# Attention stacks put together in DRAM, and the third layer's maxima taken in two halves, in a four-layer transformer kernel

## The edit

The parts of Q and K are stored to DRAM in the order of the stack, repeated as often as the stack holds them: per item 3 stores of Q and 3 of K in the second layer, 6 and 6 in the third. Each stack is then loaded whole: one load for Q; one for K in the second layer, two in the third. Before, it was one store of Q and one of K per item, and then 6 loads of Q, with 3 loads of K in the second layer and 12 in the third. The third layer's maxima go in two halves of the heads (0 to 3 with 8 to 11, then 4 to 7 with 12 to 15), and its tiles are taken in that order. The matmuls wait for the last load of the K stack. `MERGE` is another string. The diff, with the string and unchanged lines cut:

```diff
--- before.py
+++ after.py
...
 MERGE = (
-    "12ala3cl2clc2lc3l3clcl2c2lcl2clcl4cl2cl3cl2clc2lclcb3cbcjc3j2c2bcbcbjcjcjcjcj2c4j3c3jcbcb6cb4c3jcjcj"
...
-    "ihihcichchci2ci2ci2ci6c")
+    "12aca2lcl2c2lcl2c2l3clcl2c2lcl2clcl4cl2cl3cl2clclc2lcb3cb2cjb2cjcbjbcjbj2cj2c2j2c5j2cbc3jcb2cb3cbcjc"
...
+    "ih3cich2ci2ci2cici5c")
...
         HV = {1: [arena[:, 7424 + 160 * k:7584 + 160 * k].rearrange("p (t g r) -> p t g r", t=4, g=8) for k in range(NBUF)],
               2: [res[:, 576 * k:576 * k + 576].rearrange("p (t g r) -> p t g r", t=4, g=16) for k in range(NBUF)]}
         HDR = {lay: {k: [nc.dram_tensor(f"scr{lay}{k}{b}", (3, r, T), BF16, kind="Internal").ap() for b in range(NB)]
-                     for k, r in (("q", P), ("k", P), ("m0", 16), ("m1", 16))} for lay in HB}
+                     for k, r in (("m0", HG[lay] // 2), ("m1", HG[lay] // 2))} for lay in HB}
+        STACK = {lay: {k: [nc.dram_tensor(f"stack{lay}{k}{b}", (96 * 8, T), BF16, kind="Internal").ap() for b in range(NB)] for k in "qk"}
+                 for lay in HB}
 
         def kof(lay, h):
             return h % 8 // 4 * 4 + h // 8 if lay == 1 else h
+
+        def quad(n):
+            return (0, 2, 1, 3)[n]
 
         def tile_of(lay, n):
             if lay == 1:
                 hf, r = n // 4, n % 4
                 return [(8 * j + 4 * hf + r, 2 * j + hf) for j in range(4)]
-            return [(4 * n + j, 4 * n + j) for j in range(4)]
+            return [(4 * quad(n) + j, 4 * quad(n) + j) for j in range(4)]
 
         def tops_of(lay):
             if lay == 2:
-                return [((g, t, 0),) for g in range(16) for t in range(4)]
+                return [((4 * quad(n) + j, t, 0),) for n in range(4) for j in range(4) for t in range(4)]
             todo = []
             for g in (0, 8, 16, 24, 4, 12, 20, 28):
                 todo += [((g + j, t, 0),) for t in (3, 2) for j in range(4)]
...
                 todo.append(tuple((g + j, 0, j * P) for j in range(4)))
             return todo
 
-        def halves_of(lay):
-            return 2 if lay == 1 else 1
-
         def place(lay, h):
-            return 16 * (h % 8 // 4) + 4 * (h // 8) + h % 4 if lay == 1 else h
+            return HG[lay] // 2 * (h % 8 // 4) + 4 * (h // 8) + h % 4
 
         def windows(i):
             return i // 2, i % 2
...
                     pe.wait_ge(*p_sba.at(3, 7))
                     pe.wait_ge(*xadd.at("wo", 3, 1))
                     pe.wait_ge(*s_exp.at(3, 7, 1))
-                pe.wait_ge(*stack_in[b].at(lay))
+                pe.wait_ge(*stack_in[b].at(lay, "k", lay - 1))
                 i, bank = b % NBUF, maxb(lay, b, n)(*u)
                 for h, t, o in tops_of(lay)[n]:
                     k = (t + 1) * P if CAUSAL[lay] else T
...
                 m.then_inc(*mx_mm.up(lay, b, n))
 
             def mxT(lay, b, hf):
-                u, n = ("mxT", lay, b, hf), halves_of(lay)
-                for w in misc.free(*u):
-                    pe.wait_ge(*w)
-                pe.wait_ge(*mx_v.at(lay, b, (hf + 1) * len(tops_of(lay)) // n - 1))
+                u, g = ("mxT", lay, b, hf), HG[lay] // 2
+                for w in misc.free(*u):
+                    pe.wait_ge(*w)
+                pe.wait_ge(*mx_v.at(lay, b, (hf + 1) * len(tops_of(lay)) // 2 - 1))
                 v = mxr(lay, b)
-                tr4(misc(*u), lambda t: v[:, t, 16 * hf:16 * hf + 16], n=16).then_inc(*mxT_tr.up(lay, b, hf))
-                if hf == n - 1:
+                tr4(misc(*u), lambda t: v[:, t, g * hf:g * hf + g], n=g).then_inc(*mxT_tr.up(lay, b, hf))
+                if hf:
                     mxr.give((lay, b), mxT_tr.now())
 
             def ex(lay, b, s, j):
...
                     pe.wait_ge(*s_exp.at(3, 7, 1))
                 for w in scoreb.free(*u):
                     pe.wait_ge(*w)
-                pe.wait_ge(*stack_in[b].at(lay))
-                pe.wait_ge(*max_in[n // 4 if lay == 1 else 0][b].at(lay))
+                pe.wait_ge(*stack_in[b].at(lay, "k", lay - 1))
+                pe.wait_ge(*max_in[n // (4 if lay == 1 else 2)][b].at(lay))
                 g, _ = tile_of(lay, n)[j]
                 q0_, bank, causal = kb * P if CAUSAL[lay] else 0, scoreb(*u), CAUSAL[lay]
                 m = mm(bank[:, 0:T - q0_], HK[lay][i][0:HR[lay], kof(lay, g), kb * P:(kb + 1) * P],
...
                 maxb(lay, b, n).give(("mx", lay, b, n), mx_v.now())
 
             def mxT(lay, b, hf):
-                ng = tF("ng", lay, b, hf)
+                ng, g = tF("ng", lay, b, hf), HG[lay] // 2
                 for w in tF.free("ng", lay, b, hf):
                     dv.wait_ge(*w)
                 dv.wait_ge(*mxT_tr.at(lay, b, hf))
-                dv.tensor_scalar(ng[0:16], misc("mxT", lay, b, hf)[0:16, :], -1.0, None, ALU.mult).then_inc(*ng_done.up(lay, b, hf))
+                dv.tensor_scalar(ng[0:g], misc("mxT", lay, b, hf)[0:g, :], -1.0, None, ALU.mult).then_inc(*ng_done.up(lay, b, hf))
                 misc.give(("mxT", lay, b, hf), ng_done.now())
 
             def tail(lay, b, n):
...
                     if n == 0:
                         for w in ytok.free(lay, b):
                             dv.wait_ge(*w)
-                    dst = ytok(lay, b).rearrange("p t (n j i) -> p t n j i", n=4, i=8)[:, :, n, :, :]
+                    dst = ytok(lay, b).rearrange("p t (n j i) -> p t n j i", n=4, i=8)[:, :, quad(n), :, :]
                 dv.wait_ge(*vstep.now())
                 a = dv.tensor_tensor(dst, v[:, :, :, 0:D], s.unsqueeze(3).to_broadcast([P, 4, 4, D]), ALU.mult)
                 a.then_inc(*y_tok.up(lay, b, n))
...
                 tF.give(("hq", 2, b, n), part_done.now())
 
             def mxT(lay, b, hf):
-                u = lay, b, hf
+                u, g = (lay, b, hf), HG[lay] // 2
                 ng = tF("ng", *u)
                 for w in mpart.free(*u) + tF.free("hm", *u):
                     po.wait_ge(*w)
                 po.wait_ge(*ng_done.at(*u))
-                halves(ng[0:16], mpart(*u), tF("hm", *u), 16).then_inc(*part_done.up(lay, b, 2 + hf))
+                halves(ng[0:g], mpart(*u), tF("hm", *u), g).then_inc(*part_done.up(lay, b, 2 + hf))
                 tF.give(("ng", *u), part_done.now())
                 tF.give(("hm", *u), part_done.now())
 
...
                 sy.dma_start(HK[lay][i][96:HR[lay], :, :], d[f"kone{lay}"].bitcast(BF16)).then_inc(*kone_in[i].up(lay))
 
             def stack(lay, b):
-                i, dr, D = b % NBUF, HDR[lay], HD[lay]
+                i = b % NBUF
+                qd, kd, qp, kp = STACK[lay]["q"][b], STACK[lay]["k"][b], qpart(lay, b), kpart(lay, b)
+                nj = lay
+                each = P // nj
+                todo = [(j, part, n, r) for j in range(nj) for part, n, r in ((0, 3, 0), (1, 2, 3), (2, 1, 5))]
                 sy.wait_ge(*part_done.at(lay, b, 0))
-                sy.dma_start(dr["q"][b].rearrange("s r c -> r s c"), qpart(lay, b)).then_inc(*part_q[b].up(lay))
+                for j, part, n, r in todo:
+                    rows = qd.rearrange("(j m p) c -> j p m c", j=nj, p=each)[j]
+                    sy.dma_start(rows[:, r:r + n, :], qp[each * j:each * j + each, part:part + 1, :].to_broadcast([each, n, T])) \
+                        .then_inc(*part_q[b].up(lay, j, part))
                 qpart.give((lay, b), part_q[b].now())
                 sy.wait_ge(*part_done.at(lay, b, 1))
-                sy.dma_start(dr["k"][b].rearrange("s r c -> r s c"), kpart(lay, b)).then_inc(*part_k[b].up(lay))
+                for j, part, n, r in todo:
+                    rows = kd.rearrange("(j m p) c -> j p m c", j=nj, p=each)[j]
+                    sy.dma_start(rows[:, r:r + n, :], kp[each * j:each * j + each, 0:n, :]).then_inc(*part_k[b].up(lay, j, part))
                 kpart.give((lay, b), part_k[b].now())
                 if b >= NBUF:
                     sy.wait_ge(*pv_mm.at(lay, b - NBUF, 31 if lay == 1 else 15))
...
                         sy.wait_ge(*pv_mm.at(1, 2 if i == 1 else 3, 31))
                     if i == 2:
                         sy.wait_ge(*bd_mm.at(1, NBLK - 1))
-                sy.wait_ge(*part_q[b].at(lay))
-                sy.wait_ge(*part_k[b].at(lay))
-                r0 = 0
-                for part, n in ((0, 3), (1, 2), (2, 1)):
-                    qs = dr["q"][b][part].rearrange("(r g) c -> r g c", g=8)
-                    for k in range(n):
-                        r = r0 + 16 * k
-                        sy.dma_start(HQ[lay][i][r:r + 16], qs).then_inc(*stack_in[b].up(lay))
-                    ks = dr["k"][b][0:n].rearrange("s (r g) c -> (s r) g c", g=8)
-                    if lay == 1:
-                        sy.dma_start(HK[lay][i][r0:r0 + 16 * n], ks).then_inc(*stack_in[b].up(lay))
-                    else:
-                        for k in range(n):
-                            for j in range(2):
-                                r = r0 + 16 * k + D * j
```

(44 more changed lines are left out.)

## What the kernel has to compute

```python
x = x + _L1_attn_ref(xn, ...) + _L1_ffn_ref(xn, ...)     # second layer; the ffn is a mixture of 8 experts, 2 per token
x = x + _L2_attn_ref(xn, ...) + _L2_ffn_ref(xn, ...)     # third layer

# _L1_attn_ref: 16 heads of 8, split in two halves of 4 (so 32 score matrices), causal
q1, q2 = (q[..., :half], q[..., half:]); k1, k2 = (k[..., :half], k[..., half:])
a1 = _causal_attn(q1, k1, v1, scale, mask)
a2 = _causal_attn(q2, k2, v2, scale, mask)
y = concatenate([a1 - lp * a2, a1 + lp * a2], axis=-1)

# _L2_attn_ref: 16 heads of 8, not causal
scores = einsum('bhqd,bhkd->bhqk', Q, K) / sqrt(Hd)
out = einsum('bhqk,bhkd->bhqd', softmax(scores, axis=-1), V)
```

## The kernel as it stood

| | before |
|---|---|
| median of 3 runs | 1451.83 us (1448.66 to 1654.98) |
| the profiled execution, its own time | 1452.64 us |
| its span in the profile | 1450.8 us |
| TensorE (PE) busy | 1246.6 us (86%) |
| VectorE (DVE) busy | 901.1 us (62%) |
| ScalarE (ACT) busy | 695.4 us (48%) |
| GpSimd (POOL) busy | 320.6 us (22%) |
| mean granted TensorE clock | 0.918 of full speed |
| DMA | 86.11 MB in 65403 packets |

### One profiled run, no edit

How to read it: one execution, slowest core, us unless ns; L and a number is a source line. 1 busy time by engine, 2 the same in 40 slices (tenths; PEclk the granted TensorE clock), 3 DMA queues, 4 the chain that set the end, 5 groups by cost and what they waited for, 6 DMA issues and landing times.

```text
span 1450.8 us, 23631 instructions
## 1 busy us (share of the span) xinstructions
PE 1246.6 (86%) x9139; PEld 732.0 (50%) x9158; DVE 901.1 (62%) x1859; ACT 695.4 (48%) x1680; POOL 320.6 (22%) x329
## 2 busy tenths in 40 slices
PE   7858588999887685699999998937978989999999
PEld 4435256666555463366676666613533322333565
DVE  4798253455556466577677676615567777885476
ACT  3454146867544320245545544514545556576731
POOL 2331630000225104542111202152223222101000
PEclk9989769999998785799999999958989999999999
DMA  8000213422003100233533354210213032100000
GB/s 241 24 1 1 81 37 88 131 88 64 16 18 68 27 4 29 95 70 104 129 96 97 99 138 125 92 48 15 50 23 69 14 58 49 20 1 29 1 8 22
DMA packets 65403, 86.11 MB, mean 59 GB/s; under 512 B 9950, under 2 KB 49630, under 8 KB 63678
## 3 DMA queue, kind: packets, MB, share of 16 engines
q1 hardware_dynamic: 61196, 76.21, 20.1%
q0 software_dynamic: 4096, 8.40, 2.0%
HBM read 62.10 MB, written 22.48 MB: 58 GB/s over the span
## 4 chain that ended last, share of the span: by engine, by line
PE 62%; issue 11%; DVE 9%; DMA 6%; another core or an unknown queue 5%; ACT 2%; SPq 2%; POOL 1%; ACTq 0%; DVEq 0%; POOLq 0%
PE psB L426 29%; PE psA L426 26%; PE psB L430 4%; DMA arena<-scr2k 2%; PE psA L430 2%; DVE mx L1456 2%; ACT pbuf L1789 1%; DMA arena<-slots_x 1%; SPq L2032 1%; DMA wA<-in_moe 1%; DVE st L1164 1%; SPq L2040 1%; DMA arena<-scr1k 1%; DVE arena L1084 0%
## 5 line engine op out<-in xcount | busy, mean ns | idle before, releaser
L1789 ACT ACTIVATE pbuf<-psA 128x512 f32<-128x512 f32 (+3 forms) x768 | 349.9, 489 | 304.8 <-PE psA L426 248.9
L1456 DVE TENSOR_REDUCE mx<-psA 128x1 f32<-128x512 f32 (+3 forms) x520 | 326.5, 660 | 147.2 <-PE psA L426 112.9
L426 PE MATMUL psA<-arena 64*64 64x128 f32 (+7 forms) x1504 | 202.0, 298 | 39.6 <-issue 14.2
L426 PEld LDWEIGHTS psA<-arena 64*64 64x64 f32 (+3 forms) x1504 | 112.8, 136 | 116.2 <-issue 59.2
L1703 ACT ACTIVATE pbuf<-psA,st,rq 128x128 f32<-128x128 f32 x256 | 113.5, 458 | 118.9 <-DVE st L1167 97.4
L426 PE MATMUL psB<-pbuf,arena 128*64 128x128 f32 (+4 forms) x1536 | 136.6, 398 | 13.5 <-issue 9.5
L426 PE MATMUL psA<-arena,w 96*128 96x512 bf16 (+4 forms) x320 | 110.3, 397 | 12.3 <-DMA arena<-scr2k 9.7
L426 PE MATMUL psA<-w_mdiagT,w_identb 128*128 128x128 bf16 x512 | 110.5, 225 | 0.0
L1164 DVE TENSOR_REDUCE st<-psA 128x4 f32<-128x512 f32 x64 | 44.0, 687 | 92.8 <-PE psA L426 47.8
L1845 POOL CAST arena<-tF 16x512 bf16<-16x512 f32 (+1 forms) x20 | 12.1, 606 | 366.7 <-DVE tF L1465 202.3
L426 PE MATMUL psB<-xf,wA 128*128 128x128 f32 x624 | 90.4, 286 | 1.3 <-DMA wA<-in_moe 1.3
(11 more groups left out here) (317 smaller groups left out, 2254.1 us busy)
## 6 DMA issues: line engine op xcount, KB each, us to landing
wA<-in_moe SPq DMA_DIRECT2D x39, 576.0 KB
wA<-in_moe SPq DMA_DIRECT2D x39, 256.0 KB, 3.1
slots_x<-wA SPq DMA_DIRECT2D x20, 256.0 KB, 3.7
slots_y<-tH SPq DMA_DIRECT2D x18, 256.0 KB, 3.6
wA<-slots_x SPq DMA_DIRECT2D x15, 256.0 KB, 3.8
arena<-scr2k SPq DMA_DIRECT2D x48, 64.0 KB
scr1q<-arena SPq DMA_DIRECT2D x4, 384.0 KB, 3.2
scr1k<-arena SPq DMA_DIRECT2D x4, 384.0 KB, 4.4
```

The lines of the kernel that those rows point to most:

```text
L426: return pe.matmul(out, lhsT, rhs, start=start, stop=stop, skip_group_check=True)
L1456: dv.tensor_reduce(m[:, t, h:h + c], maxb(lay, b, n)("mx", lay, b, n)[:, 0:c * k].rearrange("p (c k) -> p c k", c=c), AX.X, ALU.max) \
L1789: ac.activation(pb(lay, b, s, j)[:, 0:T - q0_], scoreb("ex", lay, b, s, j)[:, 0:T - q0_], ACT.Exp, bias=0.0, scale=1.0) \
```

## Forecast, written ahead of the run

The prediction took TensorE to bound the kernel: 18.2 + 4.3 = 22.5 us of its waits go, some 4 us come back from the clock, 3 us are lost to new waits; some 24 us, so 1428 us, range 1398 to 1456.

## Timing with the edit

Change in run time: -2.6%.

| | after |
|---|---|
| median of 10 runs | 1416.09 us (1405.59 to 1420.67) |
| before, 10 runs beside them | 1453.91 us |
| ratio to before | 0.9737, 95% interval 0.9705 to 0.9769 |
| the profiled execution, its own time | 1408.04 us |
| its span in the profile | 1406.2 us |

The kernel became 2.6% faster. The profiled execution is a further one and shorter than nine of the ten, so differences of a few microseconds between its trace and another say little.

The account below looks back on a forecast made before the run.

Parts of the forecast that it names:

- TensorE sets the time, and three waits for K stacks stand in it: Second and third layers: TensorE bounds the time; its three waits for the third layer's K stack, 18.2 us, go.
- The way from the K parts to the stack falls from 23 us to 12 to 14: Third layer, first item: storing the K parts and loading the stack takes 12 to 14 us instead of about 23.
- The two forecast terms: Way to the K stack: new writes estimated at 5 to 6 us, wide loads at 4 to 6 us.
- Some 4 us come back from the clock: Third layer's three stretches, 80.5 us of matmul work at lower clock: closing the gaps gives some 4 us back.
- The halves of the maxima give nothing by themselves: Third layer: halves let exponentials begin earlier, but TensorE is full there, so they were given no gain.
- The new order costs 3 us in new small waits: No place named: new small waits of the new order take 3 us off the gain.
- The sum of 24 us: Whole kernel: removed waits and clock gain, less new small waits, make some 24 us, giving 1428 us.
- The rival: Second layer: new order and doubled writes open some 55 us of waits, giving 1485 us; slower by over 2% 0.10.

## Review

### Why the prediction held, and the step that failed

The forecast was 1428 us (1398 to 1456), with within 2% as the likeliest class; the kernel takes 1416.09 us and is 2.6% faster. The size was short by 12 us, and the class with it.

The main cause of the measured outcome is that the third layer's stacks no longer come in by 18 small loads per item. With the new way to the stacks alone (stores in stack order, wide loads), in the old order, the kernel took 1424.39 us beside 1456.59 (ratio 0.9793, 0.9744 to 0.9843), and 23.1 of the 28.5 us that went from its span went after the third layer's first K store. With only the loads cut narrow again, that kernel took 1455.14 us (0.9995, 0.9965 to 1.0024). What counts is the cut of the loads, not the arrangement in DRAM nor the longer stores. A load of 8 partitions was one 8 KB packet on each of 8 DMA engines, 0.93 us long, and the next load came about 1 us later: 46% of the 16 engines' time used, 66 GB/s. A load of 16 partitions used all of it and took about 1 us too: 126 GB/s. The wide loads, one of 96 and two of 48 partitions, used all of it with 0.51 us a packet and 270 GB/s. Narrower loads are also more loads, and no run changed one without the other; the packets show both at work.

Point by point:

- *TensorE sets the time, and three waits for K stacks stand in it.* Right. The 18.2 us of waits for the third layer's K stack fell to 1.3 us with the new way to the stacks alone, and the wait of 4.3 us in the second layer went too.
- *The way from the K parts to the stack falls from 23 us to 12 to 14.* Nearly: 22.6 us became 14.3. The stores landed 6.5 us after their first issue (5 to 6 forecast), the loads 7.33 us after the last issue (4 to 6 forecast). The two forecast terms add up to 9 to 12 us and not to 12 to 14, so both were short. The gain of 8.3 us was still nearly enough: of the longest of the three waits, 9.7 us, 1.3 us stayed, and the other two went whole. The old loads were said to be 4 to 16 partitions wide; those of the third layer are 16 for Q and 8 for K.
- *Some 4 us come back from the clock.* About right: with the new way to the stacks alone TensorE's busy time after the third layer's first K store fell by 6.1 us, over the whole kernel by 3.1 us, and its clock read 1.00 in the three stretches where it had read 0.87 to 0.94.
- *The halves of the maxima give nothing by themselves.* Right in the old order: with the new way to the stacks and the halves the kernel took 1427.43 us, 3 us over the new way to the stacks alone. In the new order their share was not measured.
- *The new order costs 3 us in new small waits.* This step failed, in sign and size. The same code took 1427.43 us in the old order (0.9811, 0.9763 to 0.9859) and 1416.09 in the new one (0.9737, 0.9705 to 0.9769): by the medians the order gave 11 us, though the two intervals overlap by a hair. With the new order only up to the third layer it took 1415.08 us (0.9735, 0.9708 to 0.9763), only from there on 1419.97 us (0.9770, 0.9745 to 0.9796). So the first two layers by themselves can give all of it, and the third layer some half; the two do not add up. The prediction gave the order a cost alone, and read from one stretch of the second layer, 620 to 680 us with 58.81 us of 60 busy, that TensorE is full there. Just ahead of it, from 560 to 640 us, TensorE waited for 24.7 us in the kernel before. With the rest of the change in place its waits there were 25.7 us in the old order and 14.9 us with the new one up to the third layer. This shows one place where the order acts; other waits grew, and how the 11 us add up is not shown.
- *The sum of 24 us.* Without the 3 us for the order it was 26.5, and the new way to the stacks alone gave 30 by its ratio (2.07% of 1454), which is 4 us more; the 26.5 lie inside that run's interval. That the total came within 12 us owes nothing to the term for the order: it was 14 us off, and the wide range took it in.
- *The rival: doubled writes and the new order open 55 us of waits in the second layer.* It did not come: that stretch is full in the kernel after, 60.00 us of 60.

One thing was not foreseen at all. With the old stores and narrow loads put back into the kernel after, so that the new order and the halves stood alone, it took 1428.74 us, 1.9% less than before: the order hides most of the slow loads, and the waits for the third layer's K stack fell from 18.2 to 3.9 us. Each half of the change gives 27 to 30 us alone, and both together 38, as they remove partly the same waits. The overlap is in the third layer: from its first K store to the end the profiled executions are 17.8 us (order and halves), 23.1 us (stacks) and 24.8 us (both) shorter than before.

### What to carry to other kernels

A wait for a load can be removed by a faster load or by an earlier call for it, and the two do not add; ask of each part of a change which waits would be left without it. Count the loads and the partitions of each: a load took about 1 us here whether it had 8 partitions or 16, those of 8 left half of the DMA engines' time unused, and writing twice the bytes, in the order in which they are read, cost less than that. A changed order of the work acts over the whole kernel, so its share can't be set to nothing because one stretch is full; look at the waits beside it.

### What the runs showed of the hardware

- Loads of 64 KB with 8 partitions used 46% of the DMA engines' time and moved 66 GB/s, where loads of 384 and 768 KB with 48 and 96 partitions used all and moved 270. Loads of 128 KB with 16 partitions used all of it too and moved 126, one load in about 1 us. A packet of 8 KB took 0.93 us with 8 partitions, 1.07 us with 16 and 0.51 us in the wide loads.
- A small transfer pays for what is queued ahead of it: a store of 24 KB landed 1.63 us after its issue where nothing stood before it, and 9.82 us after behind 18 narrow loads.
- Doubled stores did little harm: 92.40 MB for 86.11 MB, and the kernel with the doubled stores and the narrow loads took the time of before (0.9995).
